# A graph kernel's second layer: fp32 segment sums, and 2 tiles in 32 copied column by column instead of gathered

## The chip, the cores and the metric

The kernel runs on one core of a Trainium2 chip. The metric is the device time of one execution in microseconds (us), lower is better. The engines of a core run their own instruction streams and meet only through semaphores: PE (TensorE, matrix multiply), DVE (VectorE), ACT (ScalarE), POOL (GpSimd) and SP (SyncE, here a queue of DMAs).

## What is computed

Two message-passing layers over a graph of 12,500 nodes and 200,000 edges, features of width 64, edges sorted by destination. Cut to what matters:

```
x = layernorm(x + sum over edges e of x[src[e]] @ weight[type[e]], added up at dst[e])   # layer one, 16 types

h    = silu([edge_attr, x[src], x[dst]] @ W1_msg + b1_msg)                               # layer two, per edge
m    = h @ W2_msg + b2_msg
mean = segment_sum(m, dst) / (1e-06 + segment_sum(1, dst))
out  = layernorm(x + silu([x, mean] @ W1_upd + b1_upd) @ W2_upd + b2_upd)
```

## The kernel before

Edges are cut into groups of 1024: 8 tiles of 128 edges, `T = 8`. There are NG = 196 groups; the last has 3 tiles. Nodes are cut into 49 chunks of 256. U = 4 buffers ("slots") hold four groups in flight, and a chunk of nodes goes with four groups of edges. A group's destinations fit in a window of 128 nodes.

First comes a prologue (to about 215 us) that writes `y_tab`, x times each of the 16 weight matrices, to device memory.

**Layer one.** For each group POOL issues one indirect DMA per tile (line 504): 128 rows of `y_tab` into `gat`, one row per partition, by numbers that VectorE put into `idx` (L752, `put_idx`). VectorE builds a one-hot matrix of the destinations (L316). TensorE multiplies `gat` with it in fp32 (`segment_sums`, L981), and VectorE adds the result to the window in `acc` (L759, `add_window`, whose window's start it loads from `base_i` into a register, L756). Once four more groups are in, a chunk goes through `middle` and `split`: layernorm, then projections `p` (to `p_tab` in device memory, by source) and `q` (to `q_tab`, by destination).

**Layer two.** POOL again issues one indirect DMA per tile, now of rows of `p_tab` (the same line 504, the function `gather`). All engines walk the groups through `pipeline`, each with its own `edge_step`, in which the stages of several groups stand in a fixed order with fixed lags:

- lag 0: VectorE's one-hot (L316, bf16), SyncE's loads of edge features `ea` and of the window `qwin`.
- lag 1 (TR): TensorE transposes the one-hot (L1061), ScalarE copies it to `oh_t` (L624).
- lag 2 (PRE): TensorE adds up `ea` times weights (L1050) and `qwin` by `oh_t` (L1077) in `pre`; VectorE adds `gat` to it (L915, result `r`) and then puts the next numbers into `idx` (L752); ScalarE takes the silu twice, once to bf16 in `h3` (L635) and once to fp32 (L637).
- lags 3 and 4 (REST, SEG): the silu is split into three bf16 parts: VectorE subtracts (L905, L900), ScalarE copies (L629); TensorE sums the three parts by the one-hot (L1088, 24 bf16 matmuls), ScalarE copies the sum (L641).
- lag 5 (ADD): TensorE transposes it back (L1067), VectorE adds it to `acc` (L759).
- lags 11 to 13 (NODE): `node_a`, `node_b`, `node_c` finish a chunk of nodes: degree and its reciprocal (L871, L874), silu, output layer, layernorm, store.

The order within a step is the order of the instructions in each engine's stream. An engine that waits holds up all that stands behind it. POOL's stream in layer two holds nothing but this, per group:

```
pool.wait_ge(idx_sem, t.n + 1)
pool.sem_inc(pool_turns, 1)
for j in range(tiles(t)):
    pool.indirect_dma_start(...)
```

Of the kernel before, what the change touches and what calls it, by code (L numbers as in the profile page):

```python
# [8 lines left out]
I32 = mybir.dt.int32  # L9
ALU = mybir.AluOpType  # L10
# [6 lines left out]
T = 8  # L17
GE = P * T
W = 128
U = 4  # L20
EPS = 1e-5
# [58 lines left out]
def gnn_kernel(nc, x_t, src_tab, dst_tab, type_tab, edge_t, w_rel, w_msg1, b_msg1, w_msg2_t,  # L80
# [22 lines left out]
    q_tab = nc.dram_tensor("q_tab", (NP, 3 * D), BF16).ap()  # L103

    with ExitStack() as ctx:
# [33 lines left out]
        h3 = sb("h3", [P, U, 3, T * D], BF16)  # L139
        seg_s = sb("seg_s", [P, P])  # L140
# [13 lines left out]
        rinv = sb("rinv", [P, 2])  # L154
# [21 lines left out]

        y_stage = onehot
# [13 lines left out]
        seg_n, seg_f = bank[0], bank[1]  # L191
        pre = [bank[2], bank[3]]
        nodes = bank[4]
# [21 lines left out]
        s_base = sem("s_base")  # L215

# [29 lines left out]
        m_clear = sem("m_clear")  # L246

# [32 lines left out]
        f_deg = sem("f_deg")  # L280
        f_rinv = sem("f_rinv")
# [51 lines left out]
        def _(sp):  # L333
# [14 lines left out]
            for to, of in ((w_ea[0:D, 0:D], w_msg1[0:D, :]), (w_ea[D:P, D:2 * D], w_msg1[0:D, :]),  # L348
# [6 lines left out]
                sp.dma_start(to, of).then_inc(s_w, 16)  # L355

# [9 lines left out]

# [18 lines left out]

            parts = -(-(N - (NC - 1) * 2 * P) // P)
# [13 lines left out]
            with sp.If(fits > 0):  # L400
                def edge_step(at):
# [8 lines left out]
                pipeline(sp, NG, STORE, edge_step, peeled=STORE // U)  # L410
# [8 lines left out]
        def _(pool):  # L419
# [78 lines left out]
            def gather(idx_sem, gat_sems, table):  # L498
# [18 lines left out]
            with pool.If(fits > 0):  # L517
                pipeline(pool, NG, 0, gather(r_idx, r_gat, y_tab))
# [7 lines left out]
            with pool.If(fits > 0):  # L526
                pipeline(pool, NG, 0, gather(e_idx, e_gat, p_tab))
# [9 lines left out]
        def _(act):  # L537
# [36 lines left out]
            def stage_x(t, sem_, used):  # L574

                wait_from(act, used, t, 1)
                act.activation(xs[:, :], acc[0:D1, bass.ds(t.n * 2 * P, 2 * P)], ACT.Copy)\  # L577
# [18 lines left out]
            def middle(at):  # L596
                if t := at(0):
# [3 lines left out]
                    stage_x(t, m_x, m_mm)  # L601
                    deviation(t, 2 * D, 4 * D, m_mm, m_ss, m_std, m_rstd)
            pipeline(act, NC, 0, middle, 1, peeled=2)

            def node_a(t):
                stage_x(t, f_x, f_mm)
# [11 lines left out]
            with act.If(fits > 0):  # L618
                def edge_step(at):
# [6 lines left out]
                    if t := at(REST):  # L626
                        act.wait_ge(e_rest, t.n + 1)
                        n = tiles(t) * D
                        act.activation(h3[:, t.slot, 1, 0:n], r[:, t.slot, 0:n], ACT.Copy)\  # L629
                            .then_inc(e_md, 1)  # L630
                    if t := at(PRE):
                        act.wait_ge(e_sum, t.n + 1)
                        wait_from(act, e_seg, t, U)
                        n = tiles(t) * D
                        act.activation(h3[:, t.slot, 0, 0:n], r[:, t.slot, 0:n], ACT.Silu)\  # L635
                            .then_inc(e_hi, 1)
                        act.activation(r[:, t.slot, 0:n], r[:, t.slot, 0:n], ACT.Silu).then_inc(e_h, 1)  # L637
                    if t := at(SEG):
                        act.wait_ge(e_seg, t.n + 1)
                        wait_from(act, e_segt, t, 1)  # L640
                        act.activation(seg_s[:, 0:D], seg_n[:, 0:D], ACT.Copy).then_inc(e_segs, 1)  # L641
# [20 lines left out]
        def _(dve):  # L662
# [5 lines left out]
            dve.memset(seg_s[:, :], 0)  # L668
# [13 lines left out]
            def center_weights():  # L682
# [4 lines left out]
                dve.tensor_copy(w_raw[:, 2 * D:3 * D], ident[0:D, 0:D]).then_inc(s_wmid, 1)  # L687
                dve.wait_ge(s_mean, 1)
# [51 lines left out]
            dve.wait_ge(s_wps, 2)  # L740
            dve.tensor_copy(w_mid[0:D, :], nodes[0:D, 0:4 * D]).then_inc(s_wmid, 1)
            dve.tensor_copy(w_fin[:, 0:D], nodes[0:D1, 4 * D:5 * D]).then_inc(s_wfin, 1)
            dve.wait_ge(s_base, 1)
# [53 lines left out]
            def middle(t):  # L797

                inverse_deviation(t, m_std, m_rstd, m_read)
                if not (isinstance(t.n, int) and t.n == 0):  # L800
                    dve.wait_ge(m_pout, t.n * 16)
                ps = by_block(nodes[:, :])
# [31 lines left out]

            with dve.If(fits > 0):
# [3 lines left out]
                def rel_step(at):  # L839
# [9 lines left out]
                    if t := chunk_of(at(MIDDLE + 1)):  # L849
                        split(t)  # L850
                pipeline(dve, NG, MIDDLE + 1, rel_step, peeled=3)
            with dve.Else():
# [8 lines left out]
                def between(at):  # L861
                    middle(at(0))
                    split(at(0))
                pipeline(dve, NC, 0, between, 1, peeled=2)
            dve.wait_ge(m_clear, 2 * NC)

            def node_a(t):

                dve.wait_ge(f_mm, t.n + 1)
                ps = by_block(nodes[:, 0:2 * D1])  # L870
                dve.tensor_scalar(deg[:, :], ps[:, :, D], EPS_MEAN, None, ALU.add).then_inc(f_deg, 1)  # L871
                dve.wait_ge(f_deg, t.n + 1)
                wait_from(dve, f_pre, t, 1, 2)
                dve.reciprocal(rinv[:, :], deg[:, :]).then_inc(f_rinv, 1)  # L874
                dve.wait_ge(f_rinv, t.n + 1)
                wait_from(dve, f_hu, t, 1)
                for b in range(2):
                    u = x1u[:, bass.ds(t.n * 2 + b, 1), D:2 * D].rearrange("p a f -> p (a f)")
                    dve.scalar_tensor_tensor(pre_u[:, b, :], ps[:, b, 0:D], rinv[:, b:b + 1], u,
# [9 lines left out]
            with dve.If(fits > 0):  # L889
# [3 lines left out]
                def edge_step(at):  # L893
                    if t := at(0):
                        wait_from(dve, e_seg, t, 2 * U)
                        window_onehot(dve, hot_slot(t), dloc_of(t.n)).then_inc(e_hot, 1)
                    if t := at(SEG):
                        dve.wait_ge(e_md, t.n + 1)
                        n = tiles(t) * D
                        dve.tensor_tensor(h3[:, t.slot, 2, 0:n], r[:, t.slot, 0:n], h3[:, t.slot, 1, 0:n],  # L900
                                          ALU.subtract).then_inc(e_lo, 1)
                    if t := at(REST):
                        dve.wait_ge(e_h, t.n + 1)
                        n = tiles(t) * D
                        dve.tensor_tensor(r[:, t.slot, 0:n], r[:, t.slot, 0:n], h3[:, t.slot, 0, 0:n],  # L905
                                          ALU.subtract).then_inc(e_rest, 1)
                    if t := at(ADD):
                        dve.wait_ge(e_segt, t.n + 1)
                        add_window(t, seg_f, D, e_acc)
                    if t := at(PRE):  # L910
                        dve.wait_ge(e_pre, t.n + 1)
                        dve.wait_ge(e_gat[t.slot], gathered(t))
# [239 lines left out]
```

## Time and profile before

| | |
|---|---|
| time, median of 3 runs | 4211.54 us (4210.56 to 4215.67) |
| profiled execution, first to last instruction (span) | 4209.8 us; the profile has no time of its own beside the span |
| busy, share of span | POOL 72%, PE 47%, PEld (weight loads, beside PE) 41%, DVE 33%, ACT 23% |
| gathers issued by POOL | 1563 from `y_tab`, 1563 from `p_tab` |
| mean granted TensorE clock | 0.652 of full speed |

The profile is one execution taken by the hardware profiler. "Idle before" is the time in which an engine did nothing ahead of an instruction, and the name behind the arrow is what ended it; "issue" means that nothing was waited for that the profile shows. Instructions of an engine's sequencer (register arithmetic, register loads, branches) are shown as DVEq, ACTq and so on and do not count as busy.

### The profile page before, as it was taken

What the parts mean: (1) busy time and instruction counts of PE and PEld (TensorE: products, weight loads), DVE (VectorE), ACT (ScalarE), POOL (GpSimd) and SP (SyncE); (2) the same over time, 40 slices, a digit from 0 to 9 for tenths busy, and PEclk for the clock granted to TensorE, in tenths of its full rate; (3) what the DMA queues carried; (4) which work ended last, traced back from release to release, by engine and by line L of the source; (5) the groups of instructions that cost most, each with busy time, mean ns of one, the idle gap of its engine ahead of it and who ended that gap; (6) DMA issues with size and microseconds to landing.
All of it is one profiled execution on the core that took longest, in us unless ns stands there. A gap on an engine that the chain in (4) does not pass through costs nothing.

```text
span 4209.8 us, 57352 instructions
## 1 busy us (share of the span) xinstructions
PE 1981.1 (47%) x17300; PEld 1732.0 (41%) x17301; DVE 1389.8 (33%) x3316; ACT 962.4 (23%) x2064; POOL 3030.3 (72%) x3202
## 2 busy tenths in 40 slices
PE   4834343434343433433345555555555545555554
PEld 1323333333333333333334444454455445444554
DVE  6722222222222222222223343333333334333333
ACT  4800000000000000000013343343333334343343
POOL 3077777777777777777767777777777777777775
PEclk8955555556555655566556666777766677776766
DMA  7811111111111111111122222222222222222221
GB/s 234 333 39 30 30 31 29 31 31 29 31 30 30 31 30 30 31 30 31 31 48 57 58 57 56 60 56 57 60 56 57 56 60 58 57 60 57 60 56 35
DMA packets 214425, 236.29 MB, mean 56 GB/s; under 512 B 126100, under 2 KB 126100, under 8 KB 214260
## 3 DMA queue, kind: packets, MB, share of 16 engines
q0 software_dynamic: 100032, 102.63, 12.8%
q1 hardware_dynamic: 114356, 133.19, 10.5%
q8 instruction: 20, 0.33, 0.0%
q14 instruction: 17, 0.14, 0.0%
HBM read 172.98 MB, written 62.61 MB: 56 GB/s over the span
## 4 chain that ended last, share of the span: by engine, by line
POOL 62%; issue 26%; PE 7%; DVE 2%; DMA 1%; SPq 1%; ACT 1%; POOLq 1%; DVEq 1%; ACTq 0%
POOL gat L504 62%; PE bank L981 3%; PE bank L964 2%; DVE onehot L316 1%; SPq L355 1%; DMA gat<-y_tab,idx 1%; DVEq L756 0%; PE bank L997 0%; DVE onehot L726 0%; DMA y_tab<-onehot 0%; POOLq L54 0%; POOLq L501 0%; DVE idx L752 0%; DVE acc L759 0%; DVE x1u L720 0%
## 5 line engine op out<-in xcount | busy, mean ns | idle before, releaser
L504 POOL DMA_INDIRECT gat<-y_tab,idx x1563 | 1475.7, 944 | 605.1 <-issue 472.3
L504 POOL DMA_INDIRECT gat<-p_tab,idx x1563 | 1515.5, 970 | 493.0 <-issue 476.1
L981 PE MATMUL bank<-onehot,gat 128*65 128x128 f32 x3126 | 703.9, 418 | 1090.3 <-issue 776.5
L981 PEld LDWEIGHTS bank<-onehot,gat 128*65 128x65 f32 x3126 | 637.1, 228 | 1166.1 <-issue 1166.0
L316 DVE TENSOR_TENSOR onehot<-bank,dloc 128x1024 f32<-128x1024 f32 (+1 forms) x392 | 477.1, 1218 | 10.7 <-issue 7.0
L577 ACT ACTIVATE xs<-acc 65x256 f32 (+1 forms) x98 | 40.1, 409 | 1810.5 <-DVE acc L759 1810.5
L752 DVE COPY idx<-rel_i 128x8 int32 (+1 forms) x200 | 34.6, 174 | 1191.2 <-PE bank L981 1187.5
L915 DVE TENSOR_TENSOR r<-bank,gat 128x512 f32<-128x512 f32 x196 | 135.2, 690 | 868.2 <-DMA gat<-p_tab,idx 819.3
L1050 PE MATMUL bank<-w_ea,ea 128*128 128x128 f32 x1564 | 338.3, 388 | 3.4 <-DMA qwin<-q_tab 3.3
L1050 PEld LDWEIGHTS bank<-w_ea,ea 128*128 128x128 f32 x1564 | 312.7, 296 | 5.7 <-issue 3.5
L635 ACT ACTIVATE h<-r 128x512 bf16<-128x512 f32 x196 | 123.1, 628 | 822.8 <-DVE r L915 822.2
L1067 PE MATMUL bank<-ident,seg_s 128*128 128x128 f32 x196 | 81.1, 414 | 413.7 <-ACT seg_s L641 413.7
L1077 PEld LDWEIGHTS bank<-qwin,oh_t 128*128 128x128 bf16 x4689 | 240.2, 119 | 9.4
L1077 PE MATMUL bank<-qwin,oh_t 128*128 128x64 bf16 x4689 | 242.0, 223 | 0.0
L624 ACT ACTIVATE oh_t<-bank_t 128x1024 bf16<-128x1024 bf16 x196 | 198.1, 1011 | 104.3 <-PE bank_t L1061 104.2
L1067 PEld LDWEIGHTS bank<-ident,seg_s 128*128 128x128 f32 x196 | 38.4, 196 | 431.3 <-ACT seg_s L641 431.3
L759 DVE TENSOR_TENSOR acc<-bank,acc 65x128 f32 (+1 forms) x392 | 111.0, 283 | 315.6 <-PE bank L1067 184.5
L1088 PE MATMUL bank<-h,onehot 128*128 128x64 bf16 x4689 | 210.1, 210 | 7.8 <-DVE h L900 7.7
L1088 PEld LDWEIGHTS bank<-h,onehot 128*128 128x128 bf16 x4689 | 191.9, 110 | 9.2 <-DVE h L900 8.4
L1028 PE MATMUL bank<-w_fin,xs 65*128 65x65 f32 x196 | 54.7, 432 | 286.8 <-ACT xs L577 283.2
L964 PE MATMUL bank<-w_parts,x1u 128*128 128x512 bf16 x587 | 140.8, 395 | 69.6 <-DVE onehot L726 51.3
L1061 PE MATMUL bank_t<-ident_bf,onehot 128*128 128x128 bf16 x1563 | 162.7, 266 | 8.4 <-DVE onehot L316 8.3
(114 smaller groups left out, 2118.1 us busy)
## 6 DMA issues: line engine op xcount, KB each, us to landing
y_tab<-onehot SPq DMA_DIRECT2D x98, 512.0 KB, 2.7
ea<-edge_t SPq DMA_DIRECT2D x196, 256.0 KB, 2.7
gat<-y_tab,idx POOLq DMA_INDIRECT x1563, 2.4
gat<-p_tab,idx POOLq DMA_INDIRECT x1563, 2.5
qwin<-q_tab SPq DMA_DIRECT2D x196, 48.0 KB, 2.4
acc<-x_t SPq DMA_DIRECT2D x2, 2869.0 KB, 26.6
q_tab<-q_st SPq DMA_DIRECT2D x49, 96.0 KB, 1.8
p_tab<-p_st SPq DMA_DIRECT2D x49, 64.0 KB
```

Source lines behind the costliest of these rows:

```text
L316: return eng.tensor_tensor(out_ap.rearrange("p (t w) -> p t w", t=T), iota[:, 0:W].rearrange("p (a w) -> p a w", a=1).to_broadcast([P, T, W]),
L504: pool.indirect_dma_start(gat[:, t.slot, j, 0:D], None, table, bass.IndirectOffsetOnAxis(ap=idx[:, t.slot, j:j + 1], axis=0)).then_inc(gat ...
L624: act.activation(oh_t[:, t.slot % 2, 0:n], bank_t[t.slot % 2][:, 0:n], ACT.Copy)\
L635: act.activation(h3[:, t.slot, 0, 0:n], r[:, t.slot, 0:n], ACT.Silu)\
L915: dve.tensor_tensor(r[:, t.slot, 0:n * D].rearrange("p (t f) -> p t f", t=n), pre[t.slot % 2][:, 0:n * D].rearrange("p (t f) -> p t f", t= ...
L964: mm = pe.matmul(o, xp[:, bass.ds(t.n * P, P)], wp[:, cols], start=(k == 0), stop=(k == len(parts) - 1))
L981: mm = pe.matmul(ps[0:width, 0:W], rows[:, j, :], hot[:, j * W:(j + 1) * W], start=(j == 0), stop=(j == n - 1))
L1050: mm = pe.matmul(ps[:, j * D:(j + 2) * D], ea[:, slot, j // 2 * P:(j // 2 + 1) * P], w_ea[:, :], start=(j == 0), stop=stop and j == T - 2)
L1061: mm = pe.transpose(bank_t[t.slot % 2][:, j * P:(j + 1) * P], hot[:, j * W:(j + 1) * W], ident_bf[:, :])
L1067: pe.transpose(seg_f[:, 0:P], seg_s[:, :], ident[:, :]).then_inc(e_segt, 1)
L1077: mm = pe.matmul(o, oh_t[:, t.slot % 2, j * P:(j + 1) * P], qwin[:, t.slot, k * D:(k + 1) * D], start=False, stop=(j == tiles(t) - 1 and k ...
L1088: mm = pe.matmul(seg_n[:, 0:D], hot[:, j * W:(j + 1) * W], h3[:, t.slot, k, j * D:(j + 1) * D], start=(j == k == 0), stop=(j == n - 1 and ...
```

## The change

Layer two has a new form. The silu stays in fp32 in `r` and is summed by `segment_sums`, the fp32 form of layer one, so the three-way split (L900, L905, L629, L635), L641 and L1067 are gone, and NODE has lag 10. The degree's reciprocal, and the bias term that goes with it, are worked out in layer one (`degrees`, on VectorE, behind `split`; two more small matmuls in TensorE's `middle`). Also in layer one, `p_turn` transposes `p` on TensorE and ScalarE copies it into the upper half (partitions 64 to 127) of `acc`, so that every node's projection is also a column in SBUF.

In every fourth group (slot 3, `by_engine`), except the last group, POOL gathers 6 tiles instead of 8. The 256 source nodes of the other 2 tiles are picked from `acc`: ScalarE copies 128 of the columns and VectorE the other 128, one instruction per column, to `picked`; each does 32 at the end of each of its four steps of a chunk. The column's number comes from a register; the numbers are loaded 16 at a time, as 16-bit integers, from `rows_i`, which SyncE loads once per chunk. TensorE adds the picked columns to `pre` with two matmuls by the identity. The core of the diff:

```diff
+BY_ENGINE = 2
+PART = BY_ENGINE * P // (2 * U)
+LOADED = 16
...
+        def by_engine(t):
+            return t.slot == U - 1 and not (isinstance(t.n, int) and t.n == NG - 1)
+        def by_pool(t):
+            return T - BY_ENGINE if by_engine(t) else tiles(t)
...
+        def node_values(eng, t, which):
+            start = (2 * t.slot + which) * PART
+            for first in range(start, start + PART, LOADED):
+                _, nodes_ = nc.values_load_multi_w_load_instructions(
+                    rows_i[0:1, t.place // U, first:first + LOADED], engines=[eng.engine],
+                    min_val=0, max_val=N - 1, skip_runtime_bounds_check_because="they are numbers of nodes")
+                yield from zip(range(first, first + LOADED), nodes_)
...
 (SyncE, edge_step)
+                        if t.slot == U - 1 and not (isinstance(t.n, int) and t.n >= IN_LOOP):
+                            if not (isinstance(t.round, int) and t.round == 0):
+                                sp.wait_ge(e_by_act, t.round)
+                                sp.wait_ge(e_by_dve, t.round)
+                            sp.wait_ge(e_rows, (t.round + 1) * 16)
+                            load_rows(t.round + 1, 1 - t.place // U)
...
 (POOL, gather)
-                        for j in range(tiles(t)):
+                        for j in range(its_tiles(t)):
...
 (ScalarE, middle)
+                    act.wait_ge(m_ptr, t.n + 1)
+                    act.activation(acc[D:P, bass.ds(t.n * 2 * P, 2 * P)], p_ps[D:P, 0:2 * P], ACT.Copy)\
+                        .then_inc(m_pt, 1)
...
 (ScalarE, edge_step)
-                    if t := at(REST):
-                        act.wait_ge(e_rest, t.n + 1)
-                        act.activation(h3[:, t.slot, 1, 0:n], r[:, t.slot, 0:n], ACT.Copy)\
-                            .then_inc(e_md, 1)
...
-                        act.activation(h3[:, t.slot, 0, 0:n], r[:, t.slot, 0:n], ACT.Silu)\
-                            .then_inc(e_hi, 1)
                         act.activation(r[:, t.slot, 0:n], r[:, t.slot, 0:n], ACT.Silu).then_inc(e_h, 1)
-                    if t := at(SEG):
-                        act.activation(seg_s[:, 0:D], seg_n[:, 0:D], ACT.Copy).then_inc(e_segs, 1)
...
+                    if is_picked(t := at(0)):
+                        if t.slot == 0:
+                            act.wait_ge(e_rows, (t.round + 1) * 16)
+                            wait_from(act, e_pre, t, U + 1)
+                            act.sem_inc(act_turns, 1)
+                        for e, node in node_values(act, t, 0):
+                            ins = act.activation(picked[D:P, t.place // U, e:e + 1],
+                                                 acc[D:P, bass.ds(node, 1)], ACT.Copy)
+                        if t.slot == U - 1:
+                            ins.then_inc(e_by_act, 1)
...
 (VectorE, layer one)
+            def degrees(t):
+                ratio = rinv[:, bass.ds(t.n * 2, 2)]
+                dve.tensor_scalar(deg[:, :], deg_ps[:, 0:2], EPS_MEAN, None, ALU.add).then_inc(m_degs, 1)
+                dve.wait_ge(m_degs, t.n * N_DEG + 1)
+                dve.reciprocal(ratio, deg[:, :]).then_inc(m_degs, 1)
+                dve.wait_ge(m_degs, t.n * N_DEG + 2)
+                dve.tensor_tensor(drat[:, :], deg_ps[:, 0:2], ratio, ALU.mult).then_inc(m_degs, 1)
+                dve.wait_ge(m_degs, t.n * N_DEG + 3)
+                dve.wait_ge(m_read, t.n + 1)
+                for b in range(2):
+                    u = x1u[:, bass.ds(t.n * 2 + b, 1), D:2 * D].rearrange("p a f -> p (a f)")
+                    ins = dve.scalar_tensor_tensor(u, bias_d[:, :], drat[:, b:b + 1], u, ALU.mult, ALU.add)
+                ins.then_inc(m_degs, 1)
...
 (VectorE, edge_step)
-                        dve.tensor_tensor(h3[:, t.slot, 2, 0:n], r[:, t.slot, 0:n], h3[:, t.slot, 1, 0:n],
-                                          ALU.subtract).then_inc(e_lo, 1)
-                        dve.tensor_tensor(r[:, t.slot, 0:n], r[:, t.slot, 0:n], h3[:, t.slot, 0, 0:n],
-                                          ALU.subtract).then_inc(e_rest, 1)
...
+                        n, more = by_pool(t), BY_ENGINE if by_engine(t) else 0
+                        if more:
+                            dve.tensor_copy(r[:, t.slot, n * D:(n + more) * D],
+                                            pre[t.slot % 2][:, n * D:(n + more) * D])
...
+                        for e, node in node_values(dve, t, 1):
+                            ins = dve.tensor_tensor(picked[D:P, t.place // U, e:e + 1],
+                                                    acc[D:P, bass.ds(node, 1)], zero[D:P, :], ALU.add)
+                        if t.slot == U - 1:
+                            ins.then_inc(e_by_dve, 1)
...
 (TensorE)
+            def p_turn(t):
+                pe.wait_ge(m_p, t.n + 1)
+                wait_from(pe, m_pt, t, 1)
+                for b in range(2):
+                    mm = pe.matmul(p_ps[D:P, b * P:(b + 1) * P], p_st[:, b, :], ident[:, :], start=True, stop=True)
+                mm.then_inc(m_ptr, 1)
...
+                        if by_engine(t):
+                            pe.wait_ge(e_by_act, t.round + 1)
+                            pe.wait_ge(e_by_dve, t.round + 1)
+                            for b in range(BY_ENGINE):
+                                j = T - BY_ENGINE + b
+                                mm = pe.matmul(pre[t.slot % 2][:, j * D:(j + 1) * D],
+                                               picked[D:P, t.place // U, b * P:(b + 1) * P], ident[D:P, D:P],
+                                               start=False, stop=(b == BY_ENGINE - 1))
...
-                        for j in range(n):
-                            for k in range(3):
-                                mm = pe.matmul(seg_n[:, 0:D], hot[:, j * W:(j + 1) * W],
-                                               h3[:, t.slot, k, j * D:(j + 1) * D],
-                                               start=(j == k == 0), stop=(j == n - 1 and k == 2))
+                        segment_sums(seg[t.slot % 2], window_rows(t), D, onehot[:, t.slot, :], tiles(t))\
+                            .then_inc(e_seg, 1)
```

## Rows read from the trace of the kernel before

**Rows 1.** The page: busy time by engine, and the chain that ended last.
```profile
PE 1981.1 (47%) x17300; PEld 1732.0 (41%) x17301; DVE 1389.8 (33%) x3316; ACT 962.4 (23%) x2064; POOL 3030.3 (72%) x3202
...
POOL 62%; issue 26%; PE 7%; DVE 2%; DMA 1%; SPq 1%; ACT 1%; POOLq 1%; DVEq 1%; ACTq 0%
```

**Rows 2.** Waits, 2300 to 4150 us: total us, times, longest.
```profile
DVE r L915 <- DMA gat<-p_tab,idx: 753.4, 171, 6.7
...
POOL gat L504 <- issue: 442.5, 1452, 0.3
...
DVE deg L871 <- PE bank L1028: 113.0, 45, 2.6
```

**Rows 3.** Timeline of POOL, each layer's first and last gather: start, duration, [idle before].
```profile
216.67 1.29 POOL L504 DMA_INDIRECT gat<-y_tab,idx  x1 [129.11 <-DVE idx L752]
...
2167.36 0.94 POOL L504 DMA_INDIRECT gat<-y_tab,idx  x1 [0.30 <-issue]
2185.25 0.94 POOL L504 DMA_INDIRECT gat<-p_tab,idx  x1 [16.95 <-DVE idx L752]
...
4175.77 1.10 POOL L504 DMA_INDIRECT gat<-p_tab,idx  x1 [0.30 <-issue]
```

**Rows 4.** Windows of both layers: length; busy of PE, PEld, DVE, ACT, POOL; PEclk, DMA.
```profile
216.00:2168.00 1952.00, 774.49 (x3301) 677.11 (x3302) 462.95 (x1336) 64.24 (x283) 1475.38 (x1563) 0.58 0.16 30
2185.00:4177.00 1992.00, 1042.74 (x13276) 981.16 (x13277) 761.50 (x1631) 748.58 (x1436) 1515.55 (x1563) 0.69 0.25 58
```

**Rows 5.** Timeline near 3004 us: one lengthened gather and the operation under it.
```profile
3003.80 0.68 DVE L900 TENSOR_TENSOR h<-r,h 128x512 bf16<-128x512 f32 x1
...
3004.10 1.21 POOL L504 DMA_INDIRECT gat<-p_tab,idx  x1 [0.30 <-issue]
```

**Rows 6.** Sequencer instructions of lines 756, 759, 577: ns min/median/max, first and last start.
```profile
L756 DVEq FUSED_REGOPS  x748: 46/190/196, 232.4 to 4190.5; - x187
L756 DVEq TENSOR_LOAD <-base_i x392: 299/305/322, 232.0 to 4190.1; - x196
L756 DVEq SEQ_ASSERT  x392: 23/23/33, 232.6 to 4190.7; - x196
...
L759 DVEq FUSED_REGOPS  x392: 46/53/59, 232.6 to 4190.8; - x196
...
L577 ACTq FUSED_REGOPS  x90: 55/55/66, 373.0 to 4123.7; - x90
```

**Rows 7.** Timeline of DVE in layer one, 1011 to 1015 us.
```profile
1011.11 0.20 DVE L752 COPY idx<-rel_i 128x8 int32 x1 [7.74 <-PE bank L981]
1011.96 0.29 DVE L759 TENSOR_TENSOR acc<-bank,acc 65x128 f32 x1 [0.65 <-issue]
1015.19 0.17 DVE L785 TENSOR_SCALAR var<-ss 128x2 f32<-128x2 f32 x1 [2.94 <-ACT std L590]
1015.26 0.16 DVE L786 RECIPROCAL rstd<-std 128x2 f32<-128x2 f32 x1
```

**Rows 8.** Timeline of ACT in `node_b` of layer two.
```profile
3037.03 0.22 ACT L586 ACTIVATE sq<-bank 128x64 f32<-128x64 f32 x1 [2.06 <-PE bank L1042]
3037.15 0.19 ACT L586 ACTIVATION_READ_ACCUMULATOR sq<-bank 128x1 f32 x1
...
3039.08 0.30 ACT L590 ACTIVATE std<-ss,eps 128x2 f32<-128x2 f32 x1
3039.28 1.00 ACT L624 ACTIVATE oh_t<-bank_t 128x1024 bf16<-128x1024 bf16 x1
```

**Rows 9.** Window of one chunk of layer two, columns as in rows 4.
```profile
3021.00:3061.80 40.80, 22.02 (x274) 20.75 (x274) 15.92 (x35) 15.57 (x30) 31.05 (x33) 0.63 0.26 58
```

**Rows 10.** The page's groups: busy us, mean ns, idle before.
```profile
L635 ACT ACTIVATE h<-r 128x512 bf16<-128x512 f32 x196 | 123.1, 628 | 822.8 <-DVE r L915 822.2
...
L1088 PE MATMUL bank<-h,onehot 128*128 128x64 bf16 x4689 | 210.1, 210 | 7.8 <-DVE h L900 7.7
```

**Rows 11.** Timeline of PE in layer one: the sums of one group.
```profile
1007.30 3.65 PE L981 MATMUL bank<-onehot,gat 128*65 128x128 f32 x16 [6.36 <-issue]
```

More of the change, by code:

```diff
@@ L9 @@
 I32 = mybir.dt.int32
+I16 = mybir.dt.int16
 ALU = mybir.AluOpType
@@ L138, in gnn_kernel @@
         r = sb("r", [P, U, T * D])
-        h3 = sb("h3", [P, U, 3, T * D], BF16)
-        seg_s = sb("seg_s", [P, P])
+        h3 = sb("h3", [P, 3, 3, T * D], BF16)
+        rows_all = sb("rows_all", [NC, BY_ENGINE * P], I32)
+        rows_short = sb("rows_short", [NC, BY_ENGINE * P], I16)
+        rows_i = sb("rows_i", [1, 2, BY_ENGINE * P], I16)
+        picked = sb("picked", [P, 2, BY_ENGINE * P])
+        bias_d = sb("bias_d", [P, D])
+        drat = sb("drat", [P, 2])
         xs = sb("xs", [D1, 2 * P])
@@ L215, in gnn_kernel @@
         s_base = sem("s_base")
+        s_rows = sem("s_rows")
+        s_short = sem("s_short")
+        s_rowsout = sem("s_rowsout")
+        s_b2 = sem("s_b2")
         y_in = sems("y_in", 2)
@@ L246, in gnn_kernel @@
         m_clear = sem("m_clear")
+        m_degs = sem("m_degs")
+        m_ptr = sem("m_ptr")
+        m_pt = sem("m_pt")
         e_idx = sem("e_idx")
@@ L309, in gathered, with gathered_p, is_picked @@
             return (t.round * T + tiles(t)) * 16
+        def by_engine(t):
+            return t.slot == U - 1 and not (isinstance(t.n, int) and t.n == NG - 1)
+        def by_pool(t):
+            return T - BY_ENGINE if by_engine(t) else tiles(t)
+        def gathered_p(t):
+            return (t.round * (T - BY_ENGINE if t.slot == U - 1 else T) + by_pool(t)) * 16
+        def is_picked(t):
+            return t and not (isinstance(t.n, int) and t.n >= NG - U)
         def dloc_of(n):
@@ L496, in _, with gather @@
                 pool.wait_ge(y_out[s], 16 * len(range(s, NB, U)))
-            def gather(idx_sem, gat_sems, table):
+            def gather(idx_sem, gat_sems, table, its_tiles):
                 def step(at):
@@ L517, in _ @@
             with pool.If(fits > 0):
-                pipeline(pool, NG, 0, gather(r_idx, r_gat, y_tab))
+                pipeline(pool, NG, 0, gather(r_idx, r_gat, y_tab, tiles))
             with pool.Else():
@@ L526, in _ @@
             with pool.If(fits > 0):
-                pipeline(pool, NG, 0, gather(e_idx, e_gat, p_tab))
+                pipeline(pool, NG, 0, gather(e_idx, e_gat, p_tab, by_pool))
             with pool.Else():
@@ L850, in rel_step @@
                         split(t)
+                        degrees(t)
                 pipeline(dve, NG, MIDDLE + 1, rel_step, peeled=3)
@@ L863, in between @@
                     split(at(0))
+                    degrees(at(0))
                 pipeline(dve, NC, 0, between, 1, peeled=2)
             dve.wait_ge(m_clear, 2 * NC)
+            dve.wait_ge(m_degs, N_DEG * NC)
+            dve.wait_ge(m_pt, NC)
             def node_a(t):
                 dve.wait_ge(f_mm, t.n + 1)
[L870 to L875, printed above, removed]
+                ps = by_block(nodes[:, 0:2 * D])
                 wait_from(dve, f_hu, t, 1)
@@ L1008, in rel_step @@
                         middle(t)
+                    if t := chunk_of(at(MIDDLE + 1)):
+                        p_turn(t)
                     if t := at(0):
@@ L1020, in _, with between @@
                     windows(g, gat[:, 0, :, :], D1, 0, g_gat, (g + 1) * (16 * T))
-                pipeline(pe, NC, 0, lambda at: middle(at(0)), 1, peeled=2)
+                def between(at):
+                    middle(at(0))
+                    p_turn(at(0))
+                pipeline(pe, NC, 0, between, 1, peeled=2)
             pe.wait_ge(m_read, NC)
+            pe.wait_ge(m_degs, N_DEG * NC)
+            pe.wait_ge(m_pt, NC)
             def node_a(t):
```

126 lines of the change are left out of this document (69 added, 57 removed).

## The prediction

> **What bounds the kernel now.** I read the busy times and the chain first [rows 1]: POOL is busy for 72% of the span, no other engine for half of it, and the chain that ended last is POOL for 62% and "issue" for 26%. The next question is whether POOL ever waits. Between 2300 and 4150 us its gathers of `p_tab` are idle before themselves for 442.5 us, all of it "issue", while VectorE waits 753.4 us for them to land [rows 2]. So the second layer lasts as long as POOL takes to issue 1563 gathers. The first starts at 2185.25, the last at 4175.77 for 1.10: 1991.6 us, 1.274 a gather [rows 3]. The first layer issues as many from 216.67 to 2168.30: 1951.6 us, 1.2486 each, 0.94 busy and 0.30 between.
>
> Why is the same gather dearer in layer two, with 1515.55/1563 = 0.970 busy for 0.944 [rows 4]? The timeline shows a gather of 1.21 that started at 3004.10, while L900 (3003.80, 0.68) was running [rows 5]. Those that I looked at which were lengthened had all begun inside L900 or L905, the two subtractions that read two SBUF operands of 512 columns, and those that began beside L316, L915 or L759 were not. The excess is 1515.55 - 1475.38 = 40.2 us.
>
> The Trainium skill ("SBUF — State Buffer", Who interferes with whom) says that a VectorE instruction with two SBUF inputs contends with a GpSimd instruction that reads SBUF. The trace agrees, with 1.21 for 0.94 us. By that rule every column copy on VectorE, which has two SBUF inputs as well, speaks a little against the change.
>
> **The change, part by part.** Budgets are for a chunk: four groups, 32 tiles, of which POOL keeps 30. 48 of the 49 chunks change, so 96 gathers go.
>
> *POOL.* 1467 gathers x 1.2486 = 1831.7 us for 1991.6: -159.9. Of that, 96 x 1.2486 = 119.9 is the gathers gone, and 40.0 is L900 and L905 gone. Can the copies bring the lengthening back? There are 128 in a chunk on VectorE, of one column each, where 2 x 0.68 us a group do it now; the blocked time goes with the length of an operation. I take 0, and as the upper end the whole 40 us. A chunk then takes POOL 30 x 1.2486 = 37.46 us, if every other engine gets through a chunk in that time. The rest is about this.
>
> *A column's cost c.* No row shows a column copy or a load of 16 values, so I bound both. The sequencer computes one address per copy: that is 53 ns for L759 on VectorE and 55 for L577 on ScalarE [rows 6]. For what lies between sequencer instructions I use add_window: L752 starts at 1011.11 and L759 at 1011.96 [rows 7]; in those 0.85 us lie regops 53, load 305, regops 190, assert 23 and regops 53 [rows 6], 624 ns, which leaves 0.23 in five or six gaps, 0.04 each. A copy is 0.053 + 0.04 + 0.04 for its own dispatch = 0.133 us. On VectorE the execution hides under it: L786 follows L785, both on two columns, after 0.08 [rows 7]. On ScalarE an operation on 64 columns is followed after 0.12, one on two columns after 0.20 [rows 8]; the second changes its function, so I go by the first.
>
> The load is the unknown. One register costs 305 ns [rows 6]. Lower end: 16 values cost what one costs, (0.305 + 0.04)/16 = 0.02 a column. Upper end: each value costs a load, 0.345. The change loads 16 adjacent shorts in one call, without the check that takes regops of 190 and the assert of 23. I stand near the lower end: c = 0.133 + 0.02 = 0.15 us; ends 0.15 and 0.48.
>
> The Trainium skill ("Runtime: NRT & Kernel Launch", Instruction fetch mechanics) gives a register load as about 200 ns per register "even for bulk". By it c would be 0.33; the single loads of 305 ns can't tell. What it would do is among the rivals.
>
> *VectorE.* Busy 15.92 us in a chunk [rows 9]. L900 and L905 go, 8 x 0.68 = 5.4; remain 10.5. What sits between: add_window's path, 0.65 of idle four times [rows 7]: 2.6; node_a's wait for TensorE, 113.0/45 = 2.5 [rows 2]; short waits on its own results and the new copy of two tiles of `pre`, an estimate of 0.7. Sum 16.3, with 128 x 0.15 = 19.2 it is 35.5 of 37.46. It becomes the bound at c = 0.165: the tightest engine.
>
> *ScalarE.* Busy 15.57 [rows 9]. L635 and L629 go, 8 x 0.63 = 5.0 [rows 10] (L641 too, not counted); remain 10.5, and waits for TensorE in node_b, of which the longest is 2.06 [rows 8]: I take 3. With 19.2 it is 32.7 of 37.46; bound at c = 0.187.
>
> *TensorE.* Busy 22.02 [rows 9]. L1088 goes, 210.1/196 = 1.07 a group [rows 10]: 4.2 (L1067 too, not counted). Layer one's fp32 form comes, 3.65 a group [rows 11]: 14.6; and two picked matmuls, some 0.9. Sum 33.3 of 37.46, with the new part at the lower clock.
>
> *Waits.* Copies stand last in a step, so oh_t and silu of the next step queue behind 32 x 0.15 = 4.8 us. POOL feels this only through `idx`: that of group m+4 is put after r(m), and POOL has three groups (28 us) in hand. TensorE's wait for the copies comes two steps after them, SyncE's load of the next numbers three steps ahead. All at nothing; if the 28 us of cover were gone, a chunk would grow by 4.8.
>
> *Layer one and the seam.* degrees, p_turn and the degree matmuls lie in idle time: VectorE's is 7.74 us a group there [rows 7]. At the seam POOL waits 16.95 us for `idx` [rows 3]. In its way come two small fp32 matmuls (0.5), and degrees, some five operations of 0.16 to 0.28 with waits (1.5); for two chunks in a row +2.5, ends 1 and 5. The tail behind the last gather, 4176.9 to 4209.8, loses the split of `h` and gains fp32 sums: 0, ends -3 and 4.
>
> **Sum.** 4209.8 - 159.9 + 2.5 = 4052.4 of span. The median of the runs stands 1.7 above the span: 4054 us, 3.7% less.
>
> **Rivals.**
> 1. *POOL stays the bound* (the forecast): 4054, its own range 4035 to 4095 (the lengthening back in full: 4094). For it: three budgets below 37.46.
> 2. *The columns bind, mildly.* A load of 16 costs two or three single ones, or ScalarE does need its 0.20. At c = 0.18 VectorE takes 16.3 + 23.0 = 39.3 a chunk: 48 x 1.84 = +88, 4142. At 0.20 ScalarE takes 39.1: 4133. Against it: nothing but that single loads are cheap; the refetch of loops that have grown long would work the same way.
> 3. *TensorE.* If once a chunk a sum waits for its silu (3.65) and node_b's waits (3) hide nothing: 33.3 + 6.6 = 39.9, +117, 4171. Against it: the granted clock is 0.58 with TensorE busy 774 us in layer one, 0.69 with 1043 in layer two [rows 4]; with more work it went up.
> 4. *Slower: loads paid by the value.* Place: the sequencers of VectorE and ScalarE. It decides from a chunk of 37.46 + 157.4/48 = 40.74, on VectorE c = 0.191, a load of 16 at 0.93 us. With a load for each value, c = 0.48: 16.3 + 61.4 = 77.7, 48 x 40.2 = +1930, 5984 us. For it: all load rows are single ones, 305 ns. Against: one call, adjacent values.
>
> By the skill's 200 ns a chunk would be 16.3 + 42.2 = 58.5 and the time about 5065.
>
> **Chances.** 0.52 for 1, 0.16 for 2, 0.09 for 3, 0.20 for 4, and 0.03 that 2 or 3 just meets the old time. So faster by over 0.2% has 0.77, within 0.2% (what a measurement of this kernel can tell) 0.03, slower 0.20. The range holds 1 to 3 with their sizes, 4035 to 4205; the fourth is what it leaves out.
>
> **What would show it.** 1467 gathers of `p_tab` at a mean of 944 to 950 ns, idle before them "issue" alone; if VectorE's idx stands there, it is 2, 3 or 4. A chunk's period of 37.5 us. A load of 16 near 0.35 us, copies 0.13 apart in between, VectorE idle some 2 us a chunk. The prediction is wrong if a load of 16 takes more than about 0.6 us.

## The result, and the profile after

The changed kernel takes 5148.29 us (5148.11 to 5152.48, 4 runs) against 4211.74 before (the median of the same runs as above and one more): ratio 1.2224, 95% interval 1.2206 to 1.2241. It is 22% slower. The forecast was 4054, with a range to 4205; the result lies far outside, on the side of the fourth rival.

The page after (span 5150.5 us): busy time by engine, the chain that ended last (by engine, then by line), and the groups of the gathers and of VectorE's column copies.

```profile
PE 2429.9 (47%) x16128; PEld 2130.1 (41%) x16128; DVE 1985.7 (39%) x9265; ACT 1456.5 (28%) x7669; POOL 2898.7 (56%) x3106
...
DVEq 29%; POOL 22%; issue 22%; DVE 17%; PE 7%; SPq 1%; DMA 1%; ACTq 1%; ACT 1%; POOLq 0%
DVEq L370 25%; POOL gat L566 22%; DVE picked L1005 10%; PE bank L1069 3%; DVE r L990 2%; PE bank L1049 2%; DVEq L823 2%; DVE onehot L348 1%; PE bank L1135 1%; DVE acc L826 1%; DVE idx L819 1%; SPq L401 1%; ACTq L370 1%; DMA gat<-y_tab,idx 0%; DVEq L1005 0%
...
L566 POOL DMA_INDIRECT gat<-p_tab,idx x1467 | 1383.8, 943 | 1565.6 <-DVE idx L819 1177.0
...
L1005 DVE TENSOR_TENSOR picked<-acc,zero 64x1 f32<-64x1 f32 x6144 | 805.8, 157 | 1398.9 <-issue 1395.2
```

Against [rows 1], POOL falls from 72% to 56% and the chain now runs through DVEq, VectorE's sequencer, for 29%, of which 25% is line 370: the register load in `node_values`. The gathers are 1467 at 943 ns, as forecast, but 1177 us of the 1566 us of idle time before them now end with VectorE's `idx` (L819), where [rows 2] had "issue". VectorE itself is busy for 39%; no busy figure of an engine shows the bound. The column copies stand with 1395 us of "issue" idle before them, and what fills it is seen only in the sequencer's rows. For lines 370 and 1005 (ns minimum/median/maximum), to be set beside [rows 6]:

```profile
L370 ACTq TENSOR_LOAD <-rows_i x384: 3359/3391/3553, 2189.8 to 5099.6; - x192
L370 DVEq TENSOR_LOAD <-rows_i x384: 3581/3587/3706, 2189.8 to 5095.5; - x192
...
L1005 DVEq FUSED_REGOPS  x6144: 57/57/71, 2193.4 to 5101.1; - x199
```

A load of 16 values takes 3.587 us on VectorE and 3.391 on ScalarE, ten times what I put for it. VectorE's timeline over one step shows it: start, duration, [idle before].

```profile
3607.30 0.53 DVE L961 SCALAR_TENSOR_TENSOR pre_u<-bank,rinv,x1u 128x64 f32<-128x64 f32 x2 [2.08 <-PE bank L1135]
3611.30 2.10 DVE L1005 TENSOR_TENSOR picked<-acc,zero 64x1 f32<-64x1 f32 x16 [3.47 <-issue]
3617.00 2.09 DVE L1005 TENSOR_TENSOR picked<-acc,zero 64x1 f32<-64x1 f32 x16 [3.59 <-issue]
```

Sixteen copies take 2.09 us. The last is shown as 0.157 us, so one starts every 0.129 us (forecast 0.133). Each sixteen stands behind 3.5 to 3.6 us in which the engine has nothing to do. The seam and the tail, from POOL's timeline (answering to rows 3):

```profile
2187.97 0.94 POOL L566 DMA_INDIRECT gat<-p_tab,idx  x1 [19.64 <-DVE idx L819]
...
5116.86 0.94 POOL L566 DMA_INDIRECT gat<-p_tab,idx  x1 [0.30 <-issue]
```

From these a chunk follows: 5117.8 - 2188.0 = 2929.8 us, less 27 x 1.2486 for the last chunk (27 gathers), over 48: 60.3 us, where POOL needs 37.5. VectorE's account of it: 8 loads x 3.62 (the load and a gap) = 29.0, 128 copies x 0.129 = 16.5, and what is left, 14.8, is all other work. That last number is a remainder and is tested only where a later run meets it. The experiments start from that account.

### The profile page after: what moved, and what is told of

Its sections match the earlier page's. It is cut to its first block, busy times and chain, and to the rows that moved or that the text cites. A ratio compares the mean times of both kernels' runs of the same rounds, so it can differ in the third digit from the quotient of the medians.

```text
span 5150.5 us, 79701 instructions
## 1 busy us (share of the span) xinstructions
PE 2429.9 (47%) x16128; PEld 2130.1 (41%) x16128; DVE 1985.7 (39%) x9265; ACT 1456.5 (28%) x7669; POOL 2898.7 (56%) x3106
## 4 chain that ended last, share of the span: by engine, by line
DVEq 29%; POOL 22%; issue 22%; DVE 17%; PE 7%; SPq 1%; DMA 1%; ACTq 1%; ACT 1%; POOLq 0%
DVEq L370 25%; POOL gat L566 22%; DVE picked L1005 10%; PE bank L1069 3%; DVE r L990 2%; PE bank L1049 2%; DVEq L823 2%; DVE onehot L348 1%; PE bank L1135 1%; DVE acc L826 1%; DVE idx L819 1%; SPq L401 1%; ACTq L370 1%; DMA gat<-y_tab,idx 0%; DVEq L1005 0%
## 5 line engine op out<-in xcount | busy, mean ns | idle before, releaser
L566 POOL DMA_INDIRECT gat<-p_tab,idx x1467 | 1383.8, 943 | 1565.6 <-DVE idx L819 1177.0
L566 POOL DMA_INDIRECT gat<-y_tab,idx x1563 | 1475.8, 944 | 605.2 <-issue 472.9
L1005 DVE TENSOR_TENSOR picked<-acc,zero 64x1 f32<-64x1 f32 x6144 | 805.8, 157 | 1398.9 <-issue 1395.2
L708 ACT ACTIVATE picked<-acc 64x1 f32 x6144 | 699.8, 198 | 1088.1 <-issue 1088.1
L348 DVE TENSOR_TENSOR onehot<-bank,dloc 128x1024 f32<-128x1024 f32 x392 | 478.7, 1221 | 71.8 <-issue 63.7
L819 DVE COPY idx<-rel_i 128x8 int32 (+1 forms) x200 | 34.8, 176 | 1101.7 <-PE bank L1069 1098.1
L1069 PE MATMUL bank<-onehot,r 128*64 128x128 f32 x3126 | 453.6, 307 | 0.1
L1157 PE MATMUL bank<-w_ea,ea 128*128 128x128 f32 x1564 | 393.7, 433 | 111.0 <-ACT oh_t L690 111.0
L1069 PEld LDWEIGHTS bank<-onehot,r 128*64 128x64 f32 x3126 | 402.9, 157 | 15.1 <-ACT r L695 0.2
L1167 PEld LDWEIGHTS bank_t<-ident_bf,onehot 128*128 128x128 bf16 x1563 | 154.7, 142 | 549.1 <-DVE onehot L348 404.5
L1135 PE MATMUL bank<-w_fin,xs 64*128 64x64 f32 x196 | 53.6, 425 | 452.3 <-ACT xs L639 448.7
L695 ACT ACTIVATE r<-r 128x512 f32<-128x512 f32 x196 | 123.1, 628 | 426.5 <-DVE r L990 425.9
```

Source lines behind the costliest of these rows:

```text
L348: return eng.tensor_tensor(out_ap.rearrange("p (t w) -> p t w", t=T), iota[:, 0:W].rearrange("p (a w) -> p a w", a=1).to_broadcast([P, T, W]),
L566: pool.indirect_dma_start(gat[:, t.slot, j, 0:D], None, table, bass.IndirectOffsetOnAxis(ap=idx[:, t.slot, j:j + 1], axis=0)).then_inc(gat ...
L708: ins = act.activation(picked[D:P, t.place // U, e:e + 1], acc[D:P, bass.ds(node, 1)], ACT.Copy)
L1005: ins = dve.tensor_tensor(picked[D:P, t.place // U, e:e + 1], acc[D:P, bass.ds(node, 1)], zero[D:P, :], ALU.add)
L1069: mm = pe.matmul(ps[0:width, 0:W], rows[:, j, :], hot[:, j * W:(j + 1) * W], start=(j == 0), stop=(j == n - 1))
L1135: mm = pe.matmul(nodes[:, b * D:(b + 1) * D], xs[0:D, b * P:(b + 1) * P], w_fin[0:D, 0:D], start=True, stop=True)
```

## Experiments

Each time is set against runs of the kernel before on the same chip: 4207.3 us for the runs with one load and without picking; 4207.1 for loads of 8, 32-bit numbers with equal shares, one tile with 16 bits and two SBUF operands; 4214.4 for the operand in PSUM, the two uneven shares and one tile with 32 bits; 4204.9 for the shifted and the two aligned runs. Where only one register is loaded the wrong nodes are picked; all the other kernels compute the same as the changed one. A chunk is worked out from the time of the run with one load, in which POOL is the bound at 37.5 us: (time - 4043.6)/48 + 37.5.

**The loads alone.** One register is loaded instead of 16; the copies take the 16 columns from there on.

```diff
-                _, nodes_ = nc.values_load_multi_w_load_instructions(rows_i[0:1, t.place // U, first:first + LOADED], ...)
-                yield from zip(range(first, first + LOADED), nodes_)
+                _, (node,) = nc.values_load_multi_w_load_instructions(rows_i[0:1, t.place // U, first:first + 1], ...)
+                yield from ((first + i, node + i) for i in range(LOADED))
```

> Part changed: both engines load one register instead of 16 and take the 16 columns that follow from it, so the nodes picked are wrong and the count of copies, their form and the length of the code stay. Theory A (loads are paid by the value, and VectorE's stream is the bound): a load falls from 3.587 to about 0.305 us, a chunk on VectorE is 14.8 + 16.5 + 8 x 0.34 = 34.0 us, under POOL's 37.5, so POOL is the bound and the time is 4054 us (4040 to 4080). Theory B (the copies themselves or the refetch of the longer code are the cost): the time stays above 4800. Theory C (TensorE or the waits among the engines bind next): between 4100 and 4250.

Measured 4043.56 us, ratio 0.9611 (0.9592 to 0.9631): theory A, 10 us below its 4054, 8.8 of them in the tail (see the run without picking). All 12,288 copies (128 a chunk on each of two engines), the new order of work and the long loops are still there, and with loads at this price the change would have been 4% faster. The load, and POOL's waits in 2300 to 3900 us:

```profile
L371 DVEq TENSOR_LOAD <-rows_i x384: 282/286/296, 2185.9 to 3970.3; - x192
```
```profile
POOL gat L572 <- issue: 382.9, 1257, 0.3
```

POOL waits for "issue" again, as in [rows 2]. The nodes that follow one another are picked here and not scattered ones, but that is not where the time went: the copies are as long as before (median 156 ns). This also clears the refetch of long loops: the page counts 336 packets of the queue "q14 instruction" for 17 before, here as in the changed kernel, and a chunk still takes 37.5 us. TensorE is cleared as well, as it does here all that it does in the changed kernel, its two picked matmuls included: between 2300 and 3900 us it is busy for 1093.69 us, 25.6 a chunk.

**Which engine's loads.** The same edit under `if which == 1` (VectorE) and `if which == 0` (ScalarE).

> The same as the run with one load, on VectorE alone; ScalarE loads all its values. Wrong nodes in VectorE's half. Theory A: ScalarE becomes the bound with 8 x 3.43 + 128 x 0.106 + 13.5 = 54.5 us a chunk: 4054 + 48 x 17.0 = 4870 us (4800 to 4930). Theory D (VectorE's loads alone cost the time, ScalarE's lie in its idle time): 4054 to 4150.

> The same on ScalarE alone; VectorE loads all its values. Wrong nodes in ScalarE's half. Theory A: VectorE is the bound and nothing changes: 5148 us, within 1%. Theory E (ScalarE is the bound, or the two engines' loads delay each other): at least 150 us less.

With VectorE freed: 4598.62 us (ratio 1.0931, 1.0909 to 1.0953). With ScalarE freed: 5149.9, no change. So VectorE's stream sets the time and ScalarE's is the next bound, as theory A has it, but 270 us below its number: a chunk is (4598.6 - 4043.6)/48 + 37.5 = 49.0 us, not 54.5. Less 8 x 3.43 + 128 x 0.106 = 41.0, only 8 us of other work show, where I had 13.5. ScalarE's timeline has the reason: the silu (L701) ends at 3623.87 and the first 16 copies of the step start at 3625.66, after 1.79 us of idle for a load of 3.39; the next 16 stand behind 3.38. The first load of a step runs in part under `oh_t` and the silu. On VectorE the first load of a step above leaves 3.47 of its 3.59 us open, so little is hidden there.

**No picking.** POOL gathers all the tiles, the rest of the change stays.

```diff
 def by_engine(t):
-    return t.slot == U - 1 and not (isinstance(t.n, int) and t.n == NG - 1)
+    return False
 def is_picked(t):
-    return t and not (isinstance(t.n, int) and t.n >= NG - U)
+    return None
```

> No picking: POOL gathers all tiles, everything else of the change stays (fp32 sums, degrees and the transposed p in layer one). Theory A: POOL is the bound at 1.2486 us a gather, since the two-input subtractions are gone: 1563 x 1.2486 = 1951.6 for 1991.6, seam +2.7: 4211.7 - 40.0 + 2.7 = 4174 us, gathers of p_tab at a mean of 944 ns. Rival (the lengthening has another cause, such as more transfers in layer two): 970 ns and 4214 us. Rival (fp32 sums make TensorE the bound): above 4230.

Measured 4162.7 us, ratio 0.9892 (0.9876 to 0.9909). POOL's group, and its last gather:

```profile
L566 POOL DMA_INDIRECT gat<-p_tab,idx x1563 | 1474.6, 943 | 495.6 <-issue 476.1
```
```profile
4137.05 0.94 POOL L566 DMA_INDIRECT gat<-p_tab,idx  x1 [0.30 <-issue]
```

1563 gathers at 943 ns: the 40 us by which the gathers of the second layer were dearer are back. The new form of the layer alone is worth 1.1%. The time is 11 us below the expected 4174; 8.8 of them are the tail behind the last gather, 24.1 us (span 4162.1) instead of 32.9. I had put 0 for it.

**Is it the two SBUF operands?** To the kernel without picking, two VectorE instructions a group are added behind `put_idx`; in the control, the second operand is `iota` in PSUM, its 128 columns read four times over, and one instruction takes 0.680 us for 0.685.

```diff
+for k in range(2):
+    dve.tensor_tensor(h3[:, k, 0, :], dloc[:, 0:512], dloc[:, 512:1024], ALU.add)
```

> The kernel without picking, with two extra VectorE instructions a group behind put_idx, each adding two SBUF operands of 512 fp32 columns into a buffer that nothing reads. If two-operand reads were what lengthened the gathers before, these come back to a mean of about 965 to 975 ns and the time rises from 4163 by about 40 us to 4200. Rival (only the removed work's load on TensorE, ScalarE or memory mattered): 944 ns and 4163 us.

> The control for the run with two extra two-operand instructions: the same two additions of 512 columns, but the second operand comes from PSUM. If the lengthening needs two SBUF operands, gathers of p_tab take 943 ns and the time is that without picking, 4163 us within 0.2%. Rival (any long VectorE instruction lengthens them): 967 ns and 4199 us.

Two SBUF operands: 4199.33 us. One in PSUM: 4161.25 us. The gathers' groups, in that order:

```profile
L566 POOL DMA_INDIRECT gat<-p_tab,idx x1563 | 1511.9, 967 | 495.7 <-issue 476.1
```
```profile
L566 POOL DMA_INDIRECT gat<-p_tab,idx x1563 | 1474.8, 944 | 495.8 <-issue 476.1
```

The timeline of the first has a lengthened gather, as in [rows 5]; it begins inside the two added instructions:

```profile
3013.78 1.28 DVE L996 TENSOR_TENSOR h<-dloc 128x512 bf16<-128x512 f32 x2
...
3014.18 1.10 POOL L566 DMA_INDIRECT gat<-p_tab,idx  x1 [0.31 <-issue]
```

Shown: 24 ns x 1563 = 37 us come and go with the second SBUF operand. The Trainium skill ("SBUF — State Buffer", Who interferes with whom) says that a VectorE instruction with two SBUF inputs contends with a GpSimd instruction that reads SBUF. These two runs agree, with 967 ns beside such instructions and 944 beside the others. What the prediction feared of short ones did not come: the changed kernel's 6144 two-operand copies of one column left the gathers at 943 ns.

**What a load is paid for.** First its size, then the width of the numbers.

```diff
-LOADED = 16
+LOADED = 8
```
```diff
-rows_i = sb("rows_i", [1, 2, BY_ENGINE * P], I16)
+rows_i = sb("rows_i", [1, 2, BY_ENGINE * P], I32)
```
(`rows_short` and `rows_tab` likewise.)

> Loads of 8 values, twice as many. Theory A (the cost goes by the value): one value is 0.305 us and 16 are 3.587, so 0.219 for each further value: 8 take 0.305 + 7 x 0.219 = 1.84 us, 16 such loads with their gaps 30.1 a chunk for 29.0: +1.1 x 48 = +50, 5200 us. Rival (a call of several values has a fixed price): 8 values take about 3.5 us too, a chunk is 29 us longer and the time 6500 us.

> The numbers lie as 32-bit integers in device memory and in SBUF, 16 in a load as before. Theory A (by the value): 3.59 us a load, 5148 us as with 16 bits. Rival (by the byte or the 4-byte word): a load of 16 takes about twice as long, 7 us, +29 us a chunk, 6500 us.

Loads of 8: 5185.28 us, where the price by the value gave 5200. With 32-bit numbers: 4191.79 us, ratio 0.9961 (0.9945 to 0.9977). The loads, 8 of 16 bits and then 16 of 32 bits:

```profile
L370 DVEq TENSOR_LOAD <-rows_i x768: 1822/1826/2006, 2185.7 to 5127.0; - x192
```
```profile
L370 DVEq TENSOR_LOAD <-rows_i x384: 1095/1100/1147, 2185.8 to 4137.7; - x192
```

Of 16-bit numbers each costs 0.22 us: (3.587 - 1.826)/8. But the second result refutes both of my theories: by the value it should have been 5148, by the byte 6500. A load of 16 wider numbers takes a third of the time. VectorE's account explains both times, with its 14.8 unchanged: with loads of 8 it gives 14.8 + 16.5 + 16 x 1.86 = 61.1 us a chunk for a measured 61.3; with 32 bits 14.8 + 128 x (0.129 + 1.135/16) = 40.4, and measured is (4191.8 - 4043.6)/48 + 37.5 = 40.6.

**Other shares.** VectorE being the bound, I gave it fewer columns: 144 to 112 (loads of 18 and 14), and 152 to 104 (19 and 13).

```diff
-start = (2 * t.slot + which) * PART
-for first in range(start, start + PART, LOADED):
+start, count, loaded = ((2 * t.slot * PART, 36, 18), (2 * t.slot * PART + 36, 28, 14))[which]
+for first in range(start, start + count, loaded):
```

> Numbers of 32 bits, and the columns shared 144 to ScalarE, 112 to VectorE (36 and 28 a step, loads of 18 and 14). Theory A with a load of 16 at 1.100 us (0.286 for one value, 0.054 for each further): VectorE needs 14.8 + 112 x (0.129 + 0.073) = 37.4 us a chunk, POOL 37.46, ScalarE 13 + 144 x 0.17 = 37.5 or less. All three end together: 4043 to 4080 us; the run with one load, 4044, is the floor. Rival (budgets don't add up this near the limit, each engine delays the others): above 4100.

> The same with 152 and 104 columns (38 and 26 a step, loads of 19 and 13). VectorE needs 14.8 + 104 x 0.203 = 35.9 us, ScalarE 13 + 152 x 0.168 = 38.5 us, or 33 with the 7.7 us of other work that the run with ScalarE alone loading gave. Theory A: 4043 to 4095 us, by which of the two numbers holds for ScalarE.

4630.84 us (ratio 1.0995, 1.0977 to 1.1014) and 4794.25 (1.138, 1.1361 to 1.1399), where I had expected 4043 to 4095: by the budgets the engines were balanced, and the kernels became slower. VectorE's loads in the first, whose median lies between two kinds, and in the second; then VectorE's timeline in the first with one of each kind:

```profile
L370 DVEq TENSOR_LOAD <-rows_i x384: 1319/2258/3269, 2185.9 to 4571.0; - x192
```
```profile
L370 DVEq TENSOR_LOAD <-rows_i x384: 2940/2950/3060, 2189.9 to 4735.7; - x192
```
```profile
3612.49 1.84 DVE L1005 TENSOR_TENSOR picked<-acc,zero 64x1 f32<-64x1 f32 x14 [1.32 <-issue]
3617.50 1.83 DVE L1005 TENSOR_TENSOR picked<-acc,zero 64x1 f32<-64x1 f32 x14 [3.17 <-issue]
```

In the first, VectorE's first load starts at column 36, byte 144 (in slot 0; each further slot adds 256 bytes); the second at column 50, byte 200, which is no multiple of 16. In the second kernel both of VectorE's loads start off such a multiple, at bytes 152 and 204, and all are slow. That suggested the address. One run changes it alone: equal shares, loads of 16, the numbers 8 bytes further on.

```diff
-rows_i[0:1, t.place // U, first:first + LOADED]
+rows_i[0:1, t.place // U, first + 2:first + 2 + LOADED]
...
-sp.dma_start(rows_i[0:1, slot, :], rows_tab[bass.ds(n, 1), :])
+sp.dma_start(rows_i[0:1, slot, 2:2 + BY_ENGINE * P], rows_tab[bass.ds(n, 1), :])
```

> The run with 32-bit numbers and equal shares, loads of 16, but the numbers lie 8 bytes further on in their buffer. Theory F (a load moves four 32-bit values at once if it starts on 16 bytes, else one): 16 steps instead of 4, 3.6 us a load as with 16 bits, and 5150 us. Rival (the count of values in a load, 14 or 18, made the slow loads): 1.10 us and 4192 us.

Measured 5162.15 us, ratio 1.2272, for 4191.79 unshifted. Its load:

```profile
L370 DVEq TENSOR_LOAD <-rows_i x384: 3601/3612/3760, 2190.7 to 5107.4; - x192
```

Shown: eight bytes of address cost 970 us. VectorE's loads fit one pattern. A load costs some 0.07 us and 0.22 for each value. If the numbers have 32 bits and the load starts on a multiple of 16 bytes, it costs some 0.26 for each four values instead, and 0.22 for each that is left over. The table has what this gives beside what was measured.

| load | by the pattern, us | measured, us |
|---|---|---|
| 1 value | 0.29 | 0.286 |
| 8, 13 and 14 values, 16 bits or off 16 bytes | 1.83, 2.93, 3.15 | 1.826, 2.950, 3.17 |
| 16 values, 16 bits; 32 bits off 16 bytes | 3.59 | 3.587; 3.612 |
| 16 values, 32 bits on 16 bytes | 1.11 | 1.100 |
| 12 and 14 values, the same | 0.85, 1.29 | 0.849, 1.32 |

It is the start of the load that counts: the shifted one has aligned numbers further on, and pays for each of its 16. The pattern is a fit to durations; no row shows single accesses, and starts 4 bytes off a multiple were not run. VectorE's account gives 47.6 and 52.1 us a chunk for the two uneven shares, measured are 49.7 and 53.1; what the rest is was not looked into.

**A kernel that beats both.** By that pattern, shares whose loads are all multiples of four on 16 bytes; and, in two forms, one tile of 32 instead of two.

```diff
+count = (36, 28)
+first = 2 * t.slot * PART + which * count[0]
+for loaded in ((16, 20), (12, 16))[which]:     # and (20, 20), (12, 12) for 160 and 96
```
```diff
-BY_ENGINE = 2
+BY_ENGINE = 1
```

> 32-bit numbers, 144 columns on ScalarE and 112 on VectorE, with every load a multiple of four values on 16 bytes (16 + 20 on ScalarE, 12 + 16 on VectorE, per step). Theory F: loads of 12, 16, 20 take about 0.87, 1.10, 1.35 on VectorE's clock; VectorE needs 4 x (0.87 + 1.10 + 0.07) + 112 x 0.129 + 14.8 = 37.4 us a chunk for POOL's 37.46: 4045 to 4090 us. Rival (the budgets fail near the limit): above 4100.

> The same with 160 and 96 columns (20 + 20 and 12 + 12 a step). VectorE needs 4 x 1.81 + 96 x 0.129 + 14.8 = 34.4 us, ScalarE 4 x 2.5 + 160 x 0.106 + its other work of 7.7 to 13 = 34.7 to 40. Theory F: 4045 us if 7.7 holds, 4165 if 13 does.

> One tile of 32 copied column by column, 64 columns a chunk on each engine, POOL gathers 31. Theory A: VectorE needs 14.8 + 64 x 0.355 = 37.5 us a chunk and POOL 31 x 1.2486 = 38.7, so POOL is the bound again: 4054 + 48 x 1.25 = 4114 us (4095 to 4150), faster than the kernel before and than the one without picking (4163). Rival (a VectorE this near its limit delays the index now and then): 4150 to 4250.

> One tile of 32 picked, numbers of 32 bits. POOL is the bound in both forms of it: VectorE needs 14.8 + 64 x 0.2 = 27.6 for POOL's 38.7. Theory A: the time of the run with one tile and 16 bits, 4101 us, within 0.3%. Rival (VectorE near its limit did delay the index there): 10 us or more below it.

| kernel | us | ratio to before (95%) |
|---|---|---|
| 144 and 112, aligned | 4094.77 | 0.974 (0.9724 to 0.9756) |
| 160 and 96, aligned | 4105.52 | 0.9761 (0.9745 to 0.9778) |
| one tile, 16 bits | 4101.14 | 0.9745 (0.9728 to 0.9761) |
| one tile, 32 bits | 4102.48 | 0.9738 (0.9722 to 0.9754) |

All are 2.4 to 2.6% faster than the kernel before, of which 1.1% is the new form without any picking, and the ratios of the best three can't be told apart. One tile costs the same with slow loads as with fast ones, as POOL is the bound there: 31 x 1.2486 = 38.7 us a chunk, and measured is (4101.1 - 4043.6)/48 + 37.5 = 38.7. With 144 and 112 VectorE's loads of 12 and 16 take 0.85 and 1.10 us, as expected (the row mixes them, the timeline has them apart), but the time is 5 us above the expected range: a chunk is (4094.8 - 4043.6)/48 + 37.5 = 38.6 us where the fullest budget said 37.5. The row, and VectorE's wait in `node_a`, 2300 to 3900 us:

```profile
L371 DVEq TENSOR_LOAD <-rows_i x384: 844/987/1114, 2185.2 to 4039.9; - x192
```
```profile
DVE pre_u L963 <- PE bank L1137: 104.3, 41, 3.7
```

VectorE waits for TensorE up to 3.7 us in `node_a`, which waits in turn for ScalarE's `xs` behind its own copies. That is 2.5 us a chunk for 1.9 in the run with one load (82.7 us, 43 times), so this wait grew by 0.6. That others of the kind make up the rest of the missing 1.1 us is argued, not shown; 0.1 of it is the tail behind the last gather, 29.6 us here (4061.9 to 4091.5) for 24.1. With 160 and 96 a chunk takes 38.8 us; the time, 4105.5, lies between the 4045 and the 4165 that the two numbers for ScalarE's other work gave.

## Why the prediction was wrong, by its steps

*POOL is the bound now, at 1.2486 us a gather without the two-operand subtractions.* Right: 943 to 945 ns in every kernel without them, 967 with a stand-in. 1467 gathers take 4016.4 - 2184.2 = 1832.2 us in the run with one load for 1831.7 forecast.

*A copy costs 0.133 us.* Right: 0.129 on VectorE and 0.106 on ScalarE, whose possible floor of 0.20 did not exist.

*A load of 16 costs about what one costs.* This step failed. The prediction took "0.02 a column" with the ends 0.02 and 0.345; measured are 0.224 on VectorE, 0.214 on ScalarE. With 0.224 its own sum gives 16.3 + 128 x 0.357 = 62.0 us a chunk for a measured 60.3, and 5232 us for 5148; the mechanism that decided was rival 4, which had 0.20. Its break-even of 0.93 us a load was too low: loads of 1.10 gave 4192, still 0.4% under the old time, as VectorE's other work was 14.8 us and not 16.3 and the tail was shorter. The ground for standing "near the lower end", one call and adjacent values, was no row. The rows held only single loads, and the range went with a guess instead of with both ends. The upper end, 0.345 a value, was too high in turn: a first value costs 0.29 us, each further one 0.22.

The Trainium skill ("Runtime: NRT & Kernel Launch", Instruction fetch mechanics) says that a register load takes about 200 ns per register even for bulk. The 16-bit loads agree, with 0.22 us, and the estimate worked out from it, 5065, was 1.6% off. The 32-bit loads on 16 bytes don't agree: 1.100 us for 16 registers is 69 ns each. Where the two differ, the measurement decides.

*VectorE is the tightest engine, at 16.3 us beside the picking.* Right: the remainder was 14.8. Behind it the prediction had TensorE with 33.3 us and ScalarE with 32.7. ScalarE came next: its other work was 8, not 13.5, but its loads bound the run in which VectorE was freed. TensorE was busy for 25.6 us a chunk in the run with one load and did not bind there, so rival 3 did not come.

*The seam +2.5, layer one nothing.* Right: layer one's gathers end at 2168.3 as before, and the seam is 19.64 for 16.95 us. *The tail 0.* Wrong by 8.8 us, and outside the ends -3 and 4, where POOL is the bound: 24.1 us for 32.9. In the changed kernel it is 32.7.

*POOL feels copies only through `idx`, with 28 us in hand.* Right as a mechanism; at 60 us a chunk the cover was gone and the wait stood there (1177 us before L566).

## What to carry to other kernels

Work that an engine does by register addresses is paid in its sequencer, which no busy figure counts: cost it per instruction from the rows of the sequencer, loads first, and add it to the engine's own chunk. Where one unit price is unknown and multiplied by 12,288, keep both ends in the range, or measure that instruction first. If registers must be loaded in numbers, load 32-bit values in multiples of four from 16-byte addresses: 16 of them cost 1.10 us here, and 3.6 otherwise. And before moving work off a bound engine, look whether another's operands lengthen it, for here that free 1% needed no picking at all.

## What the runs showed of the hardware

- A register load from SBUF takes VectorE 0.286 us for one value, 1.100 for 16 values of 32 bits that start on 16 bytes, 3.612 for the same ones 8 bytes on, 3.587 for 16 of 16 bits: about 0.22 us a value, and only the aligned 32-bit load is cheaper.
- Register arithmetic and a one-column instruction together take 0.129 us on VectorE and 0.106 on ScalarE, although the instruction itself is shown as 157 and 198 ns: consecutive ones overlap.
- An indirect DMA on GpSimd that begins under a VectorE instruction with two SBUF operands of 512 columns is lengthened. With two such instructions a group the mean rises by 24 ns from 943; with the second operand in PSUM it stays at 944.
